# The mixer stage in column tiles with its order changed, and the first graph's x transposes ahead of its degrees

## Chip, cores and metric

One core of one Trainium2 chip. The metric is the device time of one execution in microseconds. The kernel before takes 1431.44 us, the median of three runs (1429.69 to 1431.56).

## The reference, cut to what the change touches

The whole network has four layers on x of 8 graphs x 1024 nodes x 128: a gated graph layer, a mixture of experts, an attention graph layer, and a layer that pools each graph into 64 slices, runs a small bidirectional state-space mixer over them and spreads the result back. All of it is fp32. The change touches the very start of the first layer and the mixer of the last:

```python
# first layer, per graph
norm = (sum(adj, -1) + 1e-6) ** -0.5
f_hom = adj @ ((layernorm(x) @ theta) * norm) * norm
# mixer: u is 64 slices x 512 of each graph, H = 8 heads of 64, state 64
zxbcdt = u @ in_w.T                      # z 512 | x 512, B 64, C 64 | dt 2*8
dt = softplus(dt + dt_bias)              # 8 forward, 8 backward
xBC = silu(causal_conv3(xBC))
dA = exp(-dt * exp(A_log))
y = forward_scan(dA, dt, B, C, x) + backward_scan(...)   # each shifted by one
y = y + x * (repeat(x @ fcD_w.T + D, 64))
yg = y * silu(z)
yg = yg * rsqrt(mean(yg ** 2) + 1e-5) * norm_w
out = yg @ out_w.T
```

## The kernel before, in words

Each engine has its own program, written out by hand, and semaphores order them. A stage is a block; a new block begins when every engine has ended the last one. The order of the work on an engine is that of its code.

*First graph (`front_stage`, L171).* SP loads X[0] and the adjacency of graph 0 in four pieces (`load_adj`, L382), then the weights, X[1], the adjacency of graph 1. ScalarE writes the normalised x (`normalise_in`, L827). TensorE does `degrees(0)` (L670: sums over the adjacency with a 128x32 weight of ones, four column tiles side by side), `degree_transposes(0)` (L680) and only then, behind `deg_ready`, `x_transposes(0)` (L624), because both use the PSUM tile TP. `transform(0)` (L645) multiplies by three weights. VectorE makes `deg`, then the layernorm sums of graph 1; GpSimd takes their power, then `norm` (L581); VectorE reads the transform with it (`read_transform`, L952).

*Mixer (`hydra_stage`, L2166).* The 8 x 64 slices of all graphs lie on 512 columns (ROWS_ALL); the 512 channels are KT = 4 tiles of 128 rows. One `project` (L2264) is four matmuls of 128x128 weights with 512 moving columns. In code order:
- TensorE: dt projection (a weight of 16 columns, L2270), B and C, four x tiles, z 0 and 1, four small transposes of dt (L2280), z 2 and 3, the products of C and B (G_, L2291), 16 transposes of x (L2300), the skip weights x @ fcD_w.T already repeated over each head (16 full products, L2307), the y products with `mix` (L2318), 16 output products and 4 column sums of the squares (L2325, L2331), 64 folds with the last weight into M (L2360).
- VectorE: softplus of dt on tiles of 16 x 512 (`tmp`, L2191, L2452 to L2470), the convolutions (`convolve`, L2422), gates of B, C and x (L2431), `spread` (L2440: dt as diagonal blocks), a scan of 2048 columns forward and one backward over the decays (L2487, L2492), the product of all 4096 decays with G_ (L2496), the sum `mix` (L2499), four skip products (L2505), and for each tile two additions of y (L2513) and the output gate (L2515). Gates of z lie between the scans.
- ScalarE: exp and ln of the softplus, the first tap of every convolution (`tap`, L2371), the tanh of x, z, B and C, copies out of PSUM, the squares.
- SP: stores dA (L2236) and loads it back broadcast as the decays (L2240). GpSimd: scales `outw` (L2249), zeroes the ends of the decays once they are in (L2252), copies fcD into the repeated skip weights (L2256), and takes the last power (L2260).

The stage behind it (`deslicing_stage`, L2530) begins with TensorE's product with M. Only two lines need quoting:

```python
DT_, BC_, G_ = K_[6], K_[4], K_[2]     # L2204
Z_ = [K_[7], K_[5], K_[0], K_[1]]      # L2206: z 2 and 3 take over the banks of x 0 and 1
```

## Time and profile before

| | |
|---|---|
| median of three runs | 1431.44 us |
| the profiled execution | 1430.97 us |
| its span, first to last instruction | 1429.2 us |
| TensorE busy | 1348.6 us |
| mixer, first product to the next stage's first | 1283.53 to 1366.95 us |
| start of the first degrees | 16.59 us |
| VectorE's first read of the transform | 30.56 us |

A row of a timeline gives the start, the time over which its instructions ran, the engine and line, and in brackets how long the engine sat idle before it and what released it. "128*32" is the shape of a matmul's weight, the second shape that of the moving tile. An fp32 matmul is two instructions, so a count is twice that of the code. PEld is the loading of a weight, PEclk the share of the full clock that TensorE was granted.

### The profile page before, as it was taken

To read this page: it belongs to the slowest core of one execution; us is meant where nothing else is said; L and a number is where in the kernel's file an instruction comes from. 1 tells how busy PE (TensorE), PEld (TensorE's weight loads), DVE (VectorE), ACT (ScalarE), POOL (GpSimd) and SP (SyncE) were. 2 spreads that over 40 slices of the span, in tenths; PEclk is the share of its full clock that TensorE was granted. 3 is DMA by queue.
4 is the path that set the end of the run, shared out by engine and by line. 5 is a ranking of instruction groups with operands and counts; after the bars stand their busy time and mean duration, and the time that the engine had idled before them with its cause. 6 is when DMAs were issued, how large, how long until landed. Compare 5 with 4: busy or idle time off the path is not lost. (4 is left out here: it accounts for less than half of the span.)

```text
span 1429.2 us, 27447 instructions
## 1 busy us (share of the span) xinstructions
PE 1348.6 (94%) x10127; PEld 808.1 (57%) x10127; DVE 970.7 (68%) x2153; ACT 792.0 (55%) x1327; POOL 570.9 (40%) x496
## 2 busy tenths in 40 slices
PE   4999999999999999986899999999998889999998
PEld 1455555668999999752233233333232567764498
DVE  2467887633333333457989999999995999948633
ACT  2466655643444444436677787777773768854100
POOL 2027776762555555301202323222151789951000
PEclk9999999999999999999999999999999999999999
DMA  9757747355888878554434533423422402004034
GB/s 313 269 177 265 284 153 231 116 183 153 251 244 247 251 242 248 170 169 153 137 99 132 163 97 119 126 90 105 129 80 59 132 15 60 1 10 87 1 106 133
DMA packets 199832, 214.37 MB, mean 150 GB/s; under 512 B 22677, under 2 KB 156309, under 8 KB 199700
## 3 DMA queue, kind: packets, MB, share of 16 engines
q1 hardware_dynamic: 191284, 195.24, 44.4%
q0 software_dynamic: 8416, 17.38, 3.4%
q8 instruction: 81, 1.33, 0.4%
q14 instruction: 51, 0.42, 0.1%
HBM read 170.51 MB, written 42.06 MB: 149 GB/s over the span
## 5 line engine op out<-in xcount | busy, mean ns | idle before, releaser
L1541 ACT ACTIVATE c_AH<-c_S 128x2048 f32<-128x2048 f32 x128 | 240.7, 1881 | 130.1 <-PE c_S L1406 129.8
L1575 DVE TENSOR_TENSOR c_AH<-c_AH,c_A 128x2048 f32<-128x2048 f32 x128 | 292.1, 2286 | 24.1 <-ACT c_AH L1541 20.6
L866 ACT ACTIVATE a_A<-a_DG,a_A 128x256 f32<-128x256 f32 (+2 forms) x202 | 94.8, 509 | 193.4 <-PE a_DG L724 192.2
L617 POOL DMA_INDIRECT ys<-a_A,a_targets x135 | 131.2, 972 | 143.6 <-DVE a_A L1079 125.1
L1364 POOL TENSOR_TENSOR c_raw<-c_deg,c_power 128x16 f32<-128x16 f32 x16 | 58.2, 3636 | 243.1 <-DVE c_deg L1632 243.1
L591 POOL DMA_INDIRECT rows<-a_S,a_slots x128 | 132.2, 1032 | 51.6 <-issue 51.3
L1433 PE MATMUL c_DG<-c_AH,c_ones 128*32 128x512 f32 x1024 | 137.3, 608 | 8.6 <-DVE c_AH L1575 8.6
L1406 PE MATMUL c_S<-c_Q,c_K 32*128 32x512 f32 x928 | 132.4, 640 | 5.1 <-ACT c_AH L1541 3.1
L1419 PE MATMUL c_YA<-c_AH,c_XT 128*32 128x512 f32 x1024 | 131.9, 593 | 0.3 <-DVE c_XT L1642 0.3
L694 PE MATMUL a_AG<-a_A,x 128*128 128x512 f32 x256 | 114.5, 596 | 0.0
L724 PE MATMUL a_DG<-a_A 128*128 128x256 f32 (+2 forms) x356 | 99.4, 403 | 1.9 <-DMA a_A<-xT_all 1.8
L737 PE MATMUL a_AG<-a_A 128*128 128x128 f32 x800 | 96.9, 275 | 0.0
L737 PEld LDWEIGHTS a_AG<-a_A 128*128 128x128 f32 x800 | 93.6, 192 | 4.4 <-issue 3.8
L737 PE MATMUL a_TP<-a_A 128*128 128x128 f32 x792 | 95.9, 276 | 0.0
L737 PEld LDWEIGHTS a_TP<-a_A 128*128 128x128 f32 x792 | 92.5, 192 | 3.3 <-issue 2.8
L1406 PEld LDWEIGHTS c_S<-c_Q,c_K 32*128 32x128 f32 x928 | 36.3, 183 | 82.3 <-ACT c_AH L1541 63.9
L724 PE MATMUL a_FG<-a_A 128*128 128x256 f32 (+2 forms) x324 | 82.1, 376 | 0.0
L694 PEld LDWEIGHTS a_AG<-a_A,x 128*128 128x128 f32 x256 | 47.5, 190 | 58.1 <-issue 56.0
L1433 PEld LDWEIGHTS c_DG<-c_AH,c_ones 128*32 128x32 f32 x1024 | 20.4, 108 | 106.1 <-issue 81.5
L1074 DVE TENSOR_TENSOR a_targets<-a_A,a_spare_rows 128x2 uint32<-128x2 f32 (+1 forms) x75 | 12.1, 161 | 93.9 <-PE a_AG L737 48.5
L1858 POOL TENSOR_TENSOR s_SW<-s_SW,s_top 128x512 f32<-128x512 f32 x64 | 66.9, 1045 | 21.0 <-DVE s_top L2044 20.6
L866 ACT ACTIVATE a_A<-a_FG,a_A 128x256 f32<-128x256 f32 (+2 forms) x162 | 71.9, 470 | 2.1 <-PE a_FG L724 2.1
(414 smaller groups left out, 2506.6 us busy)
## 6 DMA issues: line engine op xcount, KB each, us to landing
a_A<-in_dram SPq DMA_DIRECT2D x76, 578.0 KB, 5.1
a_A<-in_dram SPq DMA_DIRECT2D x32, 1024.0 KB, 10.0
c_A<-in_dram SPq DMA_DIRECT2D x128, 256.0 KB, 2.6
a_A<-rows SPq DMA_DIRECT2D x60, 130.0 KB
G<-ys SPq DMA_DIRECT2D x10, 512.0 KB, 5.1
a_X<-in_dram SPq DMA_DIRECT2D x8, 512.0 KB, 12.8
a_R<-in_dram SPq DMA_DIRECT2D x8, 512.0 KB, 4.8
stream<-a_R SPq DMA_DIRECT2D x8, 512.0 KB, 10.1
```

What stands on the lines that cost most here:

```text
L591: pool.indirect_dma_start(rows, bass.IndirectOffsetOnAxis(ap=slots[:, k, T * i + t:T * i + t + 1], axis=0), S[i % 3][k][:, t, :], None, bo ...
L617: pool.indirect_dma_start(ys, bass.IndirectOffsetOnAxis(ap=targets[g % NY][:, t:t + 1], axis=0), Y[g % NY][:, t, :], None, bounds_check=ys ...
L694: mm = pe.matmul(AG[:, half(h)], F[:, t, :], adj(i)[:, t, half(h)], start=(t == 0), stop=(t == T - 1))
L724: pe.matmul(up_bank(g, f)[:, 0:n], w_of(g)[:, f * P:(f + 1) * P], xT_of(g)[:, 0:n], start=True, stop=True).then_inc(up_psum, 1)
L737: mm = pe.matmul(YB[g % 2][:, t, :], hT[g % 2][:, f, t * P:(t + 1) * P], w_of(g)[:, F_N + FT + f * D:F_N + FT + (f + 1) * D], start=(f == ...
L866: act.activation(hT[g % 2][:, f, 0:size(g)], up_bank(g, f)[:, 0:size(g)], ACT.Gelu, bias=w_of(g)[:, F_N + f:F_N + f + 1]).then_inc(h_ready, 1)
L1406: mm = pe.matmul(S[:, h, :], keys[rows, t * P:(t + 1) * P], queries[rows, :], start=True, stop=True)
L1419: mm = pe.matmul(YA[h * HD:(h + 1) * HD, half, :], XT[:, t, h * HD:(h + 1) * HD], ah[:, h, :], start=(t == 0), stop=(t == T - 1))
L1433: mm = pe.matmul(DG[h * HD:(h + 1) * HD, :], ones[:, :], ah[:, h, :], start=(t == 0), stop=(t == T - 1))
L1541: act.activation(AH[g % UNITS][:, :, :], S[:, :, :], ACT.Sigmoid, scale=HD ** -0.5).then_inc(att_ready, 1)
L1575: dve.tensor_tensor(ah[:, :, :], ah[:, :, :], A[g % ADJ_BUFS][:, :].unsqueeze(1).to_broadcast([P, HEADS, HALF]), ALU.mult).then_inc(ah_dve, 1)
L1858: pool.tensor_tensor(SW[k][:, :, :], SW[k][:, :, :], top[n % 3][:, :].unsqueeze(2).to_broadcast([P, SH, G_N]), ALU.subtract).then_inc(cent ...
```

## The change

At the start, the x transposes and their copies go ahead of the degrees of graph 0; the degree transposes then wait for the copies. In the mixer:
- dt is projected in four column tiles: each block of 128 columns of `st` uses a 128x32 weight and lands on its own 32 partitions, so that the softplus works on 128 x 128. One transpose replaces four. dA is stored by four DMAs. `dtb` and `A` are loaded as 128 values by two DMAs where there were four (the host repeats them).
- TensorE's order: x 0 and 1, the dt transpose, x 2 and 3, the products of C and B, then the four z.
- ScalarE takes the tanh of B and C before the taps of x 1 to 3; VectorE alternates convolutions and gates, and has its z gates after each scan and `spread`. GpSimd scales `outw` only behind `dts`.
- ScalarE copies G_ to SBUF; GpSimd multiplies the forward decays by it, VectorE the backward ones.
- The skip weights are computed for the heads alone (four column tiles), copied, expanded by a mask of ones that GpSimd builds, and D is added by ScalarE; GpSimd multiplies them with x, behind `mix`.
- The sums of squares are taken in four column tiles, copied, and turned by four small products.

The diff, cut to its core and moved left by eight columns (the constant LANE is 32; declarations of semaphores and tiles are left out):

```diff
...
     def x_transposes(i):
         pe.wait_ge(xn_ready, i + 1)
-        pe.wait_ge(deg_ready, i + 1)
+        if i > 0:
+            pe.wait_ge(deg_ready, i + 1)
         for mm in transposes(pe, TP, xn, ident):
             mm.then_inc(xnT_psum, 1)
...
         if i >= 2:
             pe.wait_ge(dif_ready, i - 1)
         elif i == 1:
+            pe.wait_ge(deg_ready, 1)
+        else:
             pe.wait_ge(xnT_ready, NH)
         transposes(pe, TP, dpart[:, :].rearrange("p (t n) -> p t n", t=T), ident)[-1].then_inc(degT_psum, 1)
...
     pe.wait_ge(consts, 2)
+    x_transposes(0)
     degrees(0)
     degree_transposes(0)
     pe.wait_ge(w_loaded, 80)
     pe.wait_ge(consts, 14)
     for i in range(B):
-        x_transposes(i)
+        if i >= 1:
+            x_transposes(i)
...
     normalise_in(0)
+    copy_xnT(0)
     copy_dpart(0)
     for i in range(B):
-        copy_xnT(i)
+        if i >= 1:
+            copy_xnT(i)
...
-tmp = [M[0:DTS, k * ROWS_ALL:(k + 1) * ROWS_ALL] for k in range(6)]
+tmp = [M[:, k * P:(k + 1) * P] for k in range(6)]
 dA = tmp[5]
-dts = Z[KT - 1][0:DTS, :]
+dts = Z[KT - 1][:, 0:P]
...
-skipw = inz[:, :].rearrange("p (k c d) -> p k c d", k=KT, c=KT)
+scale_of = inz[:, :].rearrange("p (k r) -> p k r", k=KT)
+fcD_wide = sb("fcD_wide", [P, KT, LANE])
+expand = inx[:, half:half + INNER].rearrange("p (h d) -> p h d", h=SH)
+by_head = scale_of[:, KT - 1, :]
+gs, sq = sb("gs", [P, BP * G_N]), sb("sq", [P, P])
...
-DT_, BC_, G_ = K_[6], K_[4], K_[2]
+DT_, BC_, G_ = K_[6], K_[4], K_[4][:, 0:BP * G_N]
+HEADS_ = K_[7]
...
     sp.wait_ge(dA_ready, 1)
-    sp.dma_start(dA_rows, dA).then_inc(dA_stored, 16)
-    sp.wait_ge(dA_stored, 16)
+    for c in range(BP):
+        sp.dma_start(dA_rows[:, c * P:(c + 1) * P], dA[(c + 1) * LANE - DTS:(c + 1) * LANE, :]).then_inc(dA_stored, 16)
+    sp.wait_ge(dA_stored, 16 * BP)
...
+    pool.wait_ge(dts_ready, 1)
     pool.tensor_tensor(outw[:, :, :], outw[:, :, :], nw[:, :].unsqueeze(2).to_broadcast([P, KT, INNER]),
                        ALU.mult).then_inc(outw_ready, 1)
+    pool.wait_ge(x_psum, KT)
+    pool.memset(expand, 0.0).then_inc(wide_ready, 1)
+    for c in range(KT):
+        pool.wait_ge(wide_ready, 3 + c)
+        pool.affine_select(out=expand, in_=expand, compare_op=ALU.not_equal, fill=1.0, base=-c * LANE,
+                           pattern=[[-1, SH], [0, SP_]], channel_multiplier=1).then_inc(wide_ready, 1)
     pool.wait_ge(decay_loaded, 32)
     pool.memset(decay[:, 0:SH, :, 0:1], 0.0).then_inc(ends_ready, 1)
     pool.memset(decay[:, SH:DTS, :, G_N - 1:G_N], 0.0).then_inc(ends_ready, 1)
-    pool.wait_ge(z_psum, KT)
+    pool.wait_ge(gs_ready, 1)
+    pool.wait_ge(fw_ready, 1)
+    fw = decay[:, 0:SH, :, :]
+    pool.tensor_tensor(fw, fw, gs[:, :].rearrange("p (b l) -> p b l", b=BP).unsqueeze(1).to_broadcast(
+        [P, SH, BP, G_N]), ALU.mult).then_inc(fw_ready, 1)
+    pool.wait_ge(mix_ready, 1)
     for k in range(KT):
-        pool.tensor_copy(skipw[:, k, :, :].rearrange("p c (q d) -> p c q d", q=2),
-                         fcD[:, :, 2 * k:2 * k + 2].unsqueeze(3).to_broadcast([P, KT, 2, SP_])).then_inc(skip_w, 1)
+        pool.wait_ge(scale_ready, k + 1)
+        pool.tensor_tensor(XC[:, k, :], scale_of[:, k, :], XC[:, k, :], ALU.mult).then_inc(skip_ready, 1)
...
-    project(DT_[0:DTS, :], in_x, INNER + 2 * NS, DTS, dt_psum)
+    for k in range(KT):
+        for c in range(BP):
+            mm = pe.matmul(DT_[c * LANE:(c + 1) * LANE, 0:P], in_x[:, k, REST - LANE:REST], st[:, k, c * P:(c + 1) * P],
+                           start=(k == 0), stop=(k == KT - 1))
+    mm.then_inc(dt_psum, 1)
     project(BC_[:, :], in_x, INNER, 2 * NS, bc_psum)
-    for k in range(KT):
+    for k in range(2):
         project(X_[k][:, :], in_x, k * P, P, x_psum)
-    pe.wait_ge(z_loaded, 16 * KT)
-    for k in range(2):
-        project(Z_[k][:, :], in_z, k * P, P, z_psum)
-
     pe.wait_ge(dts_ready, 1)
-    for b in range(BP):
-        mm = pe.transpose(DT_[:, b * DTS:(b + 1) * DTS], dts[:, b * P:(b + 1) * P], ident[0:DTS, 0:DTS])
-    mm.then_inc(dttok_psum, 1)
+    pe.transpose(DT_[:, 0:P], dts, ident[:, :]).then_inc(dttok_psum, 1)
     for k in range(2, KT):
-        pe.wait_ge(x_conv, k - 1)
-        project(Z_[k][:, :], in_z, k * P, P, z_psum)
-
-    pe.wait_ge(x_conv, KT)
+        project(X_[k][:, :], in_x, k * P, P, x_psum)
+
     pe.wait_ge(bc_ready, 2)
     for b in range(B):
         cols = slice(b * G_N, (b + 1) * G_N)
...
         mm = pe.matmul(G_[q:q + G_N, b // 2 * G_N:(b // 2 + 1) * G_N], BC[0:NS, cols], Cm[:, cols],
                        start=True, stop=True)
     mm.then_inc(g_psum, 1)
+    pe.wait_ge(z_loaded, 16 * KT)
+    for k in range(KT):
+        if k >= 2:
+            pe.wait_ge(x_conv, k - 1)
+        project(Z_[k][:, :], in_z, k * P, P, z_psum)
+    pe.wait_ge(x_conv, KT)
+    pe.wait_ge(gs_ready, 1)
...
+    pe.wait_ge(wide_ready, KT + 3)
+    pe.wait_ge(z_ready, 1)
+    for c in range(KT):
+        mm = pe.matmul(HEADS_[c * LANE:(c + 1) * LANE, :], fcD_wide[:, c, :], XC[:, c, :], start=True, stop=True)
+    mm.then_inc(heads_psum, 1)
+    pe.wait_ge(heads_ready, 1)
     for k in range(KT):
         pe.wait_ge(z_ready, k + 1)
-        pe.wait_ge(skip_w, k + 1)
-        for c in range(KT):
-            mm = pe.matmul(Z_[k][:, :], skipw[:, k, c, :], XC[:, c, :], start=(c == 0), stop=(c == KT - 1))
-        mm.then_inc(fcd_psum, 1)
+        pe.matmul(Z_[k][:, :], expand[:, 2 * k:2 * k + 2, :].rearrange("p h d -> p (h d)"), by_head,
+                  start=True, stop=True).then_inc(fcd_psum, 1)
...
     def sum_part(k):
         pe.wait_ge(squared, k + 1)
-        mm = pe.matmul(SUM_[:, :], ones[:, :], Z[k], start=(k == 0), stop=(k == KT - 1))
+        for c in range(BP):
+            mm = pe.matmul(SUM_[c * LANE:(c + 1) * LANE, 0:P], ones[:, :], Z[k][:, c * P:(c + 1) * P],
+                           start=(k == 0), stop=(k == KT - 1))
         if k == KT - 1:
             mm.then_inc(sum_psum, 1)
+
+    def sum_transposes():
+        by_lane = ident[:, :].rearrange("p (c z) -> p c z", z=LANE)[:, :, 0]
+        pe.wait_ge(sq_ready, 1)
+        for q in range(2):
+            for s in range(2):
+                mm = pe.matmul(SUM_[s * G_N:(s + 1) * G_N, P + q * BP:P + (q + 1) * BP], sq[:, q * G_N:(q + 1) * G_N], by_lane,
+                               start=True, stop=True)
+        mm.then_inc(sumT_psum, 1)
...
     for j in range(KT):
+        if j == 2:
+            sum_transposes()
...
     act.activation(dA, dts, ACT.Exp, scale=A[:, :]).then_inc(dA_ready, 1)
+    act.wait_ge(bc_conv, 1)
+    act.activation(TH[1][:, :], BC[:, :], ACT.Tanh).then_inc(bc_tanh, 1)
     for k in range(1, KT):
         tap(XC[:, k, :], X_[k][:, :], k, x_psum, k + 1)
-    act.wait_ge(bc_conv, 1)
-    act.activation(TH[1][:, :], BC[:, :], ACT.Tanh).then_inc(bc_tanh, 1)
...
+    act.wait_ge(g_psum, 1)
+    act.activation(gs[:, :], G_, ACT.Copy).then_inc(gs_ready, 1)
...
+    act.wait_ge(heads_psum, 1)
+    act.activation(by_head, HEADS_[:, :], ACT.Copy).then_inc(heads_ready, 1)
+    for k in range(KT):
+        act.wait_ge(fcd_psum, k + 1)
+        act.activation(scale_of[:, k, :], Z_[k][:, :], ACT.Identity, bias=Dc[:, k:k + 1]).then_inc(scale_ready, 1)
...
+    act.wait_ge(sum_psum, 1)
+    act.activation(sq[:, :], SUM_[:, 0:P], ACT.Copy).then_inc(sq_ready, 1)
...
+    def gate_x(k):
+        dve.wait_ge(x_tanh, k + 1)
+        gate(XC[:, k, :], XC[:, k, :], TH[k % 2][:, :], x_ready)
+
     for k in range(KT):
         dve.wait_ge(first_tap, k + 2)
         convolve(XC[:, k, :], X_[k][:, :], cw[:, k, :], x_conv)
-    dve.wait_ge(bc_tanh, 1)
-    gate(BC[0:NS, :], BC[0:NS, :], TH[1][0:NS, :], bc_ready)
-    gate(Cm[:, :], BC[NS:2 * NS, :], TH[1][NS:2 * NS, :], bc_ready)
-    for k in range(KT):
-        dve.wait_ge(x_tanh, k + 1)
-        gate(XC[:, k, :], XC[:, k, :], TH[k % 2][:, :], x_ready)
+        if k == 0:
+            dve.wait_ge(bc_tanh, 1)
+            gate(BC[0:NS, :], BC[0:NS, :], TH[1][0:NS, :], bc_ready)
+            gate(Cm[:, :], BC[NS:2 * NS, :], TH[1][NS:2 * NS, :], bc_ready)
+        else:
+            gate_x(k - 1)
     dve.wait_ge(dttok_psum, 1)
+    dve.wait_ge(x_psum, KT)
     spread(0)
+    gate_x(KT - 1)
+    dve.wait_ge(source_read, 1)
+    dve.wait_ge(ends_ready, 2)
+    dve.tensor_tensor_scan(M[:, 0:half], M[:, 0:half], source, 0.0, ALU.mult, ALU.add).then_inc(fw_ready, 1)
+    dve.wait_ge(fw_ready, 1)
+    spread(SH)
     gate_z(0)
     gate_z(1)
-    dve.wait_ge(source_read, 1)
-    dve.wait_ge(ends_ready, 2)
-    link(dve.tensor_tensor_scan(M[:, 0:half], M[:, 0:half], source, 0.0, ALU.mult, ALU.add))
-    spread(SH)
-    gate_z(2)
-    gate_z(3)
     dve.wait_ge(source_read, 2)
     link(dve.tensor_tensor_scan(M[:, half:2 * half][:, ::-1], M[:, half:2 * half][:, ::-1], source[:, ::-1], 0.0,
                                 ALU.mult, ALU.add))
-    dve.wait_ge(g_psum, 1)
-    g_all = G_[:, 0:BP * G_N].rearrange("p (b l) -> p b l", b=BP).unsqueeze(1).to_broadcast([P, DTS, BP, G_N])
-    link(dve.tensor_tensor(decay, decay, g_all, ALU.mult))
+    gate_z(2)
+    gate_z(3)
+    dve.wait_ge(gs_ready, 1)
+    fw, bw = decay[:, 0:SH, :, :], decay[:, SH:DTS, :, :]
+    dve.tensor_tensor(bw, bw, gs[:, :].rearrange("p (b l) -> p b l", b=BP).unsqueeze(1).to_broadcast(
+        [P, SH, BP, G_N]), ALU.mult).then_inc(bw_ready, 1)
+    dve.wait_ge(bw_ready, 1)
+    dve.wait_ge(fw_ready, 2)
     by_hb = lambda a, lo, hi: a.rearrange("p h b l -> p (h b) l")[:, :, lo:hi]
-    fw, bw = decay[:, 0:SH, :, :], decay[:, SH:DTS, :, :]
     dve.tensor_tensor(by_hb(mix, 1, G_N - 1), by_hb(fw, 0, G_N - 2), by_hb(bw, 2, G_N), ALU.add)
     dve.tensor_copy(by_hb(mix, 0, 1), by_hb(bw, 1, 2))
     dve.tensor_copy(by_hb(mix, G_N - 1, G_N), by_hb(fw, G_N - 2, G_N - 1)).then_inc(mix_ready, 1)
 
-    dve.wait_ge(fcd_psum, KT)
-    for k in range(KT):
-        dve.scalar_tensor_tensor(out=XC[:, k, :], in0=Z_[k][:, :], scalar=Dc[:, k:k + 1], in1=XC[:, k, :],
-                                 op0=ALU.add, op1=ALU.mult).then_inc(skip_ready, 1)
...
-    dve.wait_ge(sum_psum, 1)
-    sq = TH[0][:, :]
-    link(dve.tensor_tensor(by_graph(sq), by_graph(SUM_[:, :]), diag[:, :].unsqueeze(1).to_broadcast([P, B, G_N]), ALU.mult))
-    link(dve.tensor_reduce(m2[:, :], by_graph(sq), AX.X, ALU.add))
-    dve.tensor_scalar(m2[:, :], m2[:, :], 1.0 / INNER, 1e-5, ALU.mult, ALU.add).then_inc(var_ready, 1)
+    dve.wait_ge(sumT_psum, 1)
+    dve.tensor_scalar(m2[:, :].rearrange("p (c q) -> p q c", q=2),
+                      SUM_[:, P:P + 2 * BP].rearrange("p (q c) -> p q c", q=2),
+                      1.0 / INNER, 1e-5, ALU.mult, ALU.add).then_inc(var_ready, 1)
...
```

## Rows read from the trace of the kernel before

**Rows 1.** The page, busy time, share and instructions of each engine.
```profile
PE 1348.6 (94%) x10127; PEld 808.1 (57%) x10127; DVE 970.7 (68%) x2153; ACT 792.0 (55%) x1327; POOL 570.9 (40%) x496
```

**Rows 2.** Timeline of the mixer, TensorE: start us, us, engine, line, operation.
```profile
1283.53 20.96 PE L2266 MATMUL h_K<-ST,h_inx 128*16 128x512 f32 x48 [0.95 <-PEq L1768]
...
1321.64 13.90 PE L2307 MATMUL h_K<-h_XC,h_inz 128*128 128x512 f32 x32
1335.47 2.74 PE L2318 MATMUL h_K<-h_inx,ST 64*64 64x64 f32 x128
...
1341.14 9.71 PE L2325 MATMUL h_K<-h_XC,h_outw 128*128 128x512 f32 x22 [0.20 <-DVE h_XC L2515]
...
1358.40 7.21 PE L2360 MATMUL h_K<-Wc,h_inz 64*64 64x128 f32 x128 [0.69 <-ACT h_inz L2408]
```

**Rows 3.** The same timeline, VectorE.
```profile
1294.05 3.34 DVE L2466 RECIPROCAL M<-M 16x512 f32<-16x512 f32 x1
...
1299.56 0.68 DVE L2470 SCALAR_TENSOR_TENSOR h_late_z<-M 16x512 f32<-16x512 f32 x1
...
1303.12 0.73 DVE L2425 SCALAR_TENSOR_TENSOR h_XC<-h_K,h_cw,h_XC 128x504 f32<-128x504 f32 x1
...
1308.19 2.87 DVE L2431 SCALAR_TENSOR_TENSOR h_XC<-xnT,h_XC 128x512 f32<-128x512 f32 x4
1311.74 2.29 DVE L2441 TENSOR_TENSOR h_inx<-h_K,h_diag 128x2048 f32<-128x2048 f32 x1 [0.69 <-PE h_K L2280]
...
1315.27 4.42 DVE L2487 TENSOR_TENSOR_SCAN M<-M,h_inx 128x2048 f32<-128x2048 f32 x1
...
1327.58 4.42 DVE L2496 TENSOR_TENSOR M<-M,h_K 128x4096 f32<-128x4096 f32 x1
1332.04 2.23 DVE L2499 TENSOR_TENSOR h_inx<-M 128x1984 f32<-128x1984 f32 x1
...
1335.58 2.73 DVE L2505 SCALAR_TENSOR_TENSOR h_XC<-h_K,h_Dc,h_XC 128x512 f32<-128x512 f32 x4 [1.11 <-PE h_K L2307]
1338.22 0.75 DVE L2513 TENSOR_TENSOR h_XC<-h_K,h_XC 128x256 f32<-128x256 f32 x2
```

**Rows 4.** The same timeline: SP's decay loads, ScalarE's last tap, GpSimd's release.
```profile
1302.62 4.47 SPq L2240 DMA_DIRECT2D M<-dA_rows  x2
...
1304.53 0.78 ACT L2373 ACTIVATE h_XC<-h_K,h_cb,h_cw 128x512 f32<-128x512 f32 x1 [2.21 <-PE h_K L2266]
...
1314.96 0.15 POOL L2252 MEMSET M<- 128x32 f32 x1 [21.25 <-DMA M<-dA_rows]
```

**Rows 5.** GpSimd: groups of instructions (busy us, mean ns, idle), and one copy's timeline.
```profile
L1858 POOL TENSOR_TENSOR s_SW<-s_SW,s_top 128x512 f32<-128x512 f32 x64 | 66.9, 1045 | 21.0 <-DVE s_top L2044 20.6
...
L2256 POOL COPY h_inz<-h_fcD 128x512 f32<-128x512 f32 x4 | 2.9, 778 | 3.7 <-PE h_K L2266 3.7
...
1318.84 1.27 POOL L2256 COPY h_inz<-h_fcD 128x512 f32<-128x512 f32 x1 [3.67 <-PE h_K L2266]
```

**Rows 6.** Timeline of the attention stage, TensorE: weights of 128x32.
```profile
768.14 0.62 PE L1466 MATMUL c_M<-W,xnT 128*32 128x128 f32 x16
768.58 1.04 PE L1419 MATMUL c_YA<-c_AH,c_XT 128*32 128x512 f32 x8
```

**Rows 7.** Slicing stage: TensorE's timeline; a window (busy, PEclk, DMA share, GB/s).
```profile
1167.97 1.01 PE L101 MATMUL s_TP<-ident,x 128*128 128x128 f32 x4 [2.25 <-issue]
...
1168.00:1168.50 0.50, 0.50 (x3) 0.50 (x4) 0.50 (x2) 0.36 (x1) 0.50 (x2) 0.57 0.00 0
```

**Rows 8.** Timeline of the first graph.
```profile
10.79 3.18 ACT L831 ACTIVATE a_xn<-a_X,a_shift,a_irstd 128x128 f32<-128x128 f32 x8 [7.27 <-DVE a_shift L943]
...
16.59 5.90 PE L677 MATMUL a_DG<-a_A,Wc 128*32 128x512 f32 x32 [16.59 <-DMA a_A<-in_dram]
...
30.56 0.35 DVE L957 TENSOR_SCALAR x<-a_DG,a_norm 128x128 f32<-128x128 f32 x1 [1.38 <-POOL a_norm L583]
...
41.12 3.64 PE L677 MATMUL a_DG<-a_A,Wc 128*32 128x512 f32 x32
```

More of the change, by code:

```diff
@@ L2132 @@
 REST = INNER + 2 * NS + DTS
+LANE = 32
 class HydraWeights:
@@ L2153, in load @@
             sp.dma_start(in_x[:, k, :], in_wT[k * P:(k + 1) * P, INNER:IN_PROJ]).then_inc(self.x_loaded, 16)
-        for h in range(2):
-            sp.dma_start(self.dtb[h * SH:(h + 1) * SH, :], col(dt_bias)).then_inc(self.small_loaded, 16)
-            sp.dma_start(self.A[h * SH:(h + 1) * SH, :], col(A_log)).then_inc(self.small_loaded, 16)
+        sp.dma_start(self.dtb[:, :], col(dt_bias)).then_inc(self.small_loaded, 16)
+        sp.dma_start(self.A[:, :], col(A_log)).then_inc(self.small_loaded, 16)
         sp.dma_start(self.cw[:, :, :], conv_w.rearrange("(k p) t -> p k t", p=P)).then_inc(self.small_loaded, 16)
@@ L2180, in hydra_stage @@
         foldw = Wc[:, :].rearrange("p (k d) -> p k d", k=KT)
-        power, ones = sb("power", [P, B]), sb("ones", [P, P])
+        power, ones = sb("power", [P, B]), sb("ones", [P, LANE])
         diag = sb("diag", [P, G_N])
@@ L2246, in _ @@
             pool.memset(ones[:, :], 1.0).then_inc(consts, 1)
+            pool.memset(fcD_wide[:, :, :], 0.0).then_inc(wide_ready, 1)
             pool.wait_ge(small_loaded, 16 * SMALL)
+            pool.wait_ge(wide_ready, 1)
+            pool.tensor_copy(fcD_wide[:, :, 0:SH], fcD[:, :, :]).then_inc(wide_ready, 1)
             pool.wait_ge(later, 32)
+            pool.wait_ge(dts_ready, 1)
             pool.tensor_tensor(outw[:, :, :], outw[:, :, :], nw[:, :].unsqueeze(2).to_broadcast([P, KT, INNER]),
                                ALU.mult).then_inc(outw_ready, 1)
+            pool.wait_ge(x_psum, KT)
[4 more added lines that the diff above has]
+                                   pattern=[[-1, SH], [0, SP_]], channel_multiplier=1).then_inc(wide_ready, 1)
             pool.wait_ge(decay_loaded, 32)
@@ L2440, in spread @@
             def spread(at):
-                dve.tensor_tensor(by_row(source), DT_[:, 0:BP * DTS].rearrange("p (b j) -> p j b", j=DTS)[:, at:at + SH, :].unsqueeze(
+                at += LANE - DTS
+                dve.tensor_tensor(by_row(source), DT_[:, 0:BP * LANE].rearrange("p (b j) -> p j b", j=LANE)[:, at:at + SH, :].unsqueeze(
                     3).to_broadcast([P, SH, BP, G_N]), diag[:, :].unsqueeze(1).unsqueeze(1).to_broadcast([P, SH, BP, G_N]),
@@ L2654, in laid_out @@
         h("conv_b").reshape(KT + 1, P).T,
-        h("dt_bias"), h("A_log"), by_tile(np.repeat(h("D"), SP_)), h("fcD_w").T, by_tile(h("norm_w")), h("out_w").T,
+        np.tile(h("dt_bias"), P // SH), np.tile(h("A_log"), P // SH), by_tile(np.repeat(h("D"), SP_)), h("fcD_w").T, by_tile(h("norm_w")), h("out_w").T,
         a["L1_ffn_out_w"].T, a["L1_ffn_out_b"],
```

11 lines of the change are left out of this document (7 added, 4 removed).

## The prediction

> **What bounds the kernel now.** The page comes first: TensorE is busy 94% of the span [rows 1], so what counts in each stage is what TensorE does or waits for. The change touches two stretches. The timeline of the mixer, 1283.5 to 1366.9 us, shows TensorE in one piece from 1283.53 to 1335.5 (projections, transposes, the 32 passes of the skip weights), then the y products until 1338.2, a wait for VectorE's gated tiles until the second one at 1341.14, the output products with the four sums, and the folds into M [rows 2]. A "pass" is one record; an fp32 matmul has two. A 512-column pass at full width costs 13.90 / 32 = 0.43 us. VectorE beside it ends the sum of `mix` at 1334.27 and its two end copies 0.2 later, 1334.47 [rows 3]; the skip passes end at 1335.54 [rows 2]. So two chains arrive together: TensorE's queue of full-width work, and VectorE's queue of gates, two scans and the products with g. A change must shorten both, and this one does. At the start of the kernel TensorE waits for the adjacency until 16.59 and then VectorE for GpSimd's `norm` until 30.56 [rows 8].
>
> **Mixer, part by part.** *Step projection.* Before: 8 passes at 0.43 = 3.4 us. After: 32 passes of 128 columns into four column tiles. The nearest row is a 128x32 weight with 128 columns: 16 passes start at 768.14 and the next product at 768.58, 0.028 a pass [rows 6], so 0.9 us, with the first result's latency 1.1. TensorE is 2.3 us ahead from here.
> *Step chain on VectorE and ScalarE.* Tiles of 16x512 become 128x128, a quarter of the columns; the reciprocal of 3.34 becomes about 1.0, four operations of 0.68 some 0.3 each. `dts` is written at 1300.24 now [rows 3]; with the 2.3 of the projection, 2.3 of the reciprocal, 1.5 of the four and about 1 of the shorter rest it comes at about 1293. It matters for its transpose and for the decays alone. The decays' round trip through DRAM: from the loads' issue at 1302.62 to GpSimd's release at 1314.96 is 12.3 us [rows 4]. There are four stores where one was; with dA at 1294.0, 1.4 us for four issues and 1.6 to land, the decays are there at 1309.3 (bound: four landings one after another, 1312.7).
> *New order on VectorE.* It is four taps, then tanh, on ScalarE. VectorE's first x gate now stands behind convolution 1 and before convolution 2, but its tanh stands behind all taps on ScalarE, and the last tap is released by the last x projection, 1304.53 now [rows 4], 1302.2 after. Tap 0.78 and tanh 0.62 put the first gate at 1303.65; queued behind it on VectorE are two convolutions, the source and both scans. VectorE idles there some 5 us and nothing earlier counts. From there: four x gates 2.87, two convolutions of two operations at 0.73 = 2.9, two sources at 2.29 = 4.6, two scans 8.84, four z gates at an x gate's 0.72 = 2.9, the g product on the backward half only (half of 4.42, 2.2), the sum 2.23 and the two copies 0.2 [rows 3]: 26.7, with 0.3 of links 27.0, so `mix` at 1330.65 against 1334.47. The scan starts at 1311.8, after the decays (slack 2.5; if all four landings are serial the scan is 0.9 late).
> *Forward product on GpSimd.* 2048 elements a partition are four times a product of 512 at 1.045 [rows 5], 4.2 us: 1316.3 to 1320.5, hidden by the source, the z gates and the second scan, needed at 1328; without that cover it would cost its 4.2.
> *Skip weights.* 32 passes (13.9 us) become 8 passes of column tiles for the heads (512 columns each, 0.9 at the degrees' 3.64 / 32 [rows 8]), a ScalarE copy and 8 full passes, 3.4 us. But TensorE cannot start them early: ScalarE's copies of the transposes stand behind its z tanhs, and tanh 2 and 3 wait for z gates 0 and 1, now behind the first scan (1318.6 to 1320). TensorE idles from 1317.7 to 1321.1, does the rest of the transposes, the heads and the expansions until 1327.2, and idles to 1330.65. What is late next is `mix`.
> *Scale on ScalarE, products on GpSimd.* Removed from VectorE: four products, 2.73 us between 1335.58 and 1338.2 [rows 3]. Added: four GpSimd products of 128x512, 1.045 each [rows 5], behind `mix`: first at 1331.7, before the y products' half (1330.65 + 1.5 = 1332.15 [rows 2]). VectorE then adds and gates, 0.75 + 0.7 a tile; the second gated tile, which really starts the output products, comes at 1332.15 + 2.9 = 1335.05, against 1341.14: **6.1 us earlier**.
> *Output block.* From then on only TensorE counts. The four full-width sums (8 passes, 3.4 us) become 32 narrow ones, 0.9 to 1.1, and 8 small passes that turn them, 0.3; the copy between lies under two output products. That is 2.1 more: **8.2 us** in all by the time the folds start (1358.40 [rows 2]). The folds, the rstd power and the copies are unchanged; two VectorE operations ahead of the power go, so it stays hidden under the last output products.
>
> **What is taken back.** Three costs have no row of their own.
> Clock: after an idle time of 2.25 us the granted clock was 0.57 and then 0.5 [rows 7], the 1.2 GHz level. The two idle times above are 3.4 us each, so it will fall, most likely in the first. Bounds: 0 (the slow passes are the expansions, which have 3.4 us of slack) and 3.0 (the slack gone and the y products twice as long, 2.7 more). I take 0.9, nearer the first, because a slow first burst fills the second idle time.
> GpSimd beside VectorE: a GpSimd copy whose mean is 0.78 took 1.27 when it began 0.85 us before the end of a scan [rows 3, 5]. So they disturb each other. GpSimd's third skip product is due at 1332.85, VectorE's first output gate, which reads two SBUF tiles, at 1332.9. Bounds: 0 (GpSimd alone gives way) and 1.5 (the gate waits 1.0 for product three, the next 0.4 for product four). I take the middle, 0.7. The Trainium skill, page "SBUF — State Buffer", section "Who interferes with whom", says that a VectorE instruction with two SBUF inputs and a GpSimd instruction that reads SBUF exclude each other for the whole instruction, whoever came first; the row agrees for GpSimd as the loser, and no row shows VectorE losing. By that rule this term is 1.5 and not 0.7.
> Building the expansion mask: a memset and four selects on 512 columns lie at 1302 to 1306, beside the first x gate; 0 to 0.7 by a 1.045 us product [rows 5]; I take 0.3, with the forward product's edge against the second scan in it.
> Mixer: 8.2 - 0.9 - 0.7 - 0.3 = **6.3 us gained**.
>
> **First graph.** x transposes move ahead of the degrees; no instruction or DMA is added, and neither SP's nor GpSimd's queue is touched. xn is ready at 13.97 [rows 8], the adjacency at 16.59, and 8 slow transposes need about 2.1 (twice the 1.06 they take now), so they fit the wait. They leave the stretch after the degrees, but there they were hidden: VectorE reads the transform only when `norm` is there, 30.56 [rows 8], four transforms having long ended. So the move itself is worth nothing. What can be worth something is the clock: the degrees' 32 passes take 5.90 here and 3.64 in the next graph [rows 8], so TensorE began at the low level. Work from 14.0 on may let it rise earlier. Bounds 0 and 2.3 (all of the difference); I take **1.0**, a little under half. The stats, powers and `norm` behind the degrees move with them. The Trainium skill, "TensorE: Matmul & The Clock Gate", section "Part 4: PE-mode transpose", says that transposes do not count as busy for the clock; no row here decides it, and by that rule this part is 0.
>
> **Sum.** 6.3 + 1.0 = 7.3. The profiled execution took 1430.97 (span 1429.2 and 1.8 around it), which gives 1423.7; it lies 0.47 under the median of 1431.44, so the forecast is **1424.1 us**.
>
> **Rivals.** (a) All terms kind: no clock loss, no exclusion, all of the start: 8.2 + 2.3 = 10.5, 1420.9. The first idle time speaks against it. Chance 0.12. (b) The transposes do not raise the clock: only the mixer gains, 6.3, 1425.1. For it: 2.1 us of slow transposes is little work. Chance 0.3, inside the range. (c) The exclusion decides: VectorE's two-input gates wait for GpSimd at each output tile and at the mask, and the clock falls before the y products. 8.2 - 1.5 - 3.0 - 0.7 = 3.0 and nothing at the start: 1428.4. For it: both idle times. Chance 0.13; within it lies the little that ends under 0.2%. (d) The other side: the column tiles of 128 columns do not overlap. A pass of this form lasts 0.27 us as a record [rows 6]; with the four tiles one after another, the 64 passes of 128 columns would cost some 0.19 each (a quarter of 0.43 for the columns, the rest half of what a record shows beyond them): 12.2 us against 1.8, 10.4 worse, 1434.5. It decides from 0.14 us a pass (7.3 / 64 + 0.028), at the step projection and the sums. The pace of rows 6 speaks against it. Chance 0.04. (e) The decays or a wait I have misplaced take back all but 2 us: 1429.4. Chance 0.06. The forecast itself has the remaining 0.35.
>
> The range is 1420.8 to 1428.6: it takes in (a), (b) and (c), and leaves out (d), (e) and the edges. 0.2%, 2.9 us, is about what a measurement of this kernel can tell from no change. Under 1428.5 counts as faster: 0.89; the same, from (e) and the tail of (c): 0.07; slower: 0.04.
>
> **What would show it.** `dts` near 1293 and the decays before 1311; VectorE idle about 5 us before its first x gate; `mix` at 1330 to 1331, less whatever the start gave; the output products running from 1335 to 1349.5; folds starting 8 us sooner less the three terms; a granted clock of 0.5 somewhere in 1319 to 1327; the first degrees under 5.9 us. The prediction is wrong if the narrow passes take over 0.1 us, if the scan waits for the decays, or if the mixer after it is not at least 4 us shorter.

## The result, and the profile after

The changed kernel takes 1424.13 us, the median of 14 runs (1419.01 to 1427.95), against 1430.49 for the kernel before in 14 runs beside it (1426.41 to 1435.53). The ratio is 0.9955 [0.9945, 0.9965], so 6.4 us faster (5.0 to 7.9), where 7.3 was forecast. The profiled execution took 1424.89 with a span of 1423.2, 6.0 under the span before.

The page's busy times, which answer to [rows 1]:

```profile
span 1423.2 us, 27538 instructions
...
PE 1337.1 (94%) x10164; PEld 803.7 (56%) x10164; DVE 962.5 (68%) x2147; ACT 795.4 (56%) x1334; POOL 582.6 (41%) x504
```

TensorE is busy 11.5 us less, and the span is only 6.0 shorter. The timeline of the mixer, TensorE, answers to [rows 2]:

```profile
1285.05 1.08 PE L2303 MATMUL h_K<-ST,h_inx 128*32 128x128 f32 x32 [0.95 <-PEq L1775]
...
1321.59 1.15 PE L2334 MATMUL h_K<-ident,h_XC 128*128 128x128 f32 x8 [2.57 <-ACT ST L2455]
...
1324.44 1.98 PE L2345 MATMUL h_K<-h_inz,h_inx 128*128 128x512 f32 x4 [0.72 <-ACT h_inz L2457]
...
1331.86 2.74 PE L2356 MATMUL h_K<-h_inx,ST 64*64 64x64 f32 x128 [3.29 <-DVE h_inx L2571]
...
1336.76 9.71 PE L2363 MATMUL h_K<-h_XC,h_outw 128*128 128x512 f32 x22 [0.49 <-DVE h_XC L2581]
1346.39 0.64 PE L2370 MATMUL h_K<-carry,h_ones 128*32 128x128 f32 x16
1346.86 0.62 PE L2370 MATMUL h_K<-h_late_z,h_ones 128*32 128x128 f32 x16
...
1349.32 0.40 PE L2380 MATMUL h_K<-ident,h_sq 128*64 128x4 f32 x8
...
1352.32 7.20 PE L2411 MATMUL h_K<-Wc,h_inz 64*64 64x128 f32 x128 [0.69 <-ACT h_inz L2468]
```

The reader sees the narrow passes at the pace of [rows 6], the two idle times that were foreseen (2.57 and 3.29), and `mix` releasing the y products. The mixer now starts at 1285.05 and not 1283.53, so times are compared from its start:

| from the mixer's first product, us | before | after | earlier |
|---|---|---|---|
| `dts` written | 16.7 | 9.8 | 6.9 |
| decays released by GpSimd | 31.4 | 25.7 | 5.7 |
| `mix` with its copies done | 50.9 | 46.8 | 4.2 |
| y products start | 51.9 | 46.8 | 5.1 |
| second output tile starts | 57.6 | 51.7 | 5.9 |
| folds start | 74.9 | 67.3 | 7.6 |
| next stage | 83.4 | 75.8 | 7.6 |

The same stretch on VectorE, which answers to [rows 3]:

```profile
1292.55 0.95 DVE L2527 RECIPROCAL M<-M 128x128 f32<-128x128 f32 x1
...
1296.27 3.55 DVE L2491 SCALAR_TENSOR_TENSOR x<-xnT,x 64x512 f32<-64x512 f32 x2
...
1304.97 0.69 DVE L2491 SCALAR_TENSOR_TENSOR h_XC<-xnT,h_XC 128x512 f32<-128x512 f32 x1 [3.60 <-ACT xnT L2443]
...
1312.42 4.42 DVE L2552 TENSOR_TENSOR_SCAN M<-M,h_inx 128x2048 f32<-128x2048 f32 x1
...
1320.27 5.54 DVE L2558 TENSOR_TENSOR_SCAN M<-M,h_inx 128x2048 f32<-128x2048 f32 x1
1325.85 1.28 DVE L2491 SCALAR_TENSOR_TENSOR h_late_z<-xnT,h_K 128x512 f32<-128x512 f32 x2
...
1334.34 0.69 DVE L2581 SCALAR_TENSOR_TENSOR h_XC<-h_XC,carry 128x512 f32<-128x512 f32 x1
...
1335.73 0.97 DVE L2581 SCALAR_TENSOR_TENSOR h_XC<-h_XC,carry 128x512 f32<-128x512 f32 x1
```

And on GpSimd, which answers to [rows 4, 5]:

```profile
1294.96 3.60 POOL L2269 TENSOR_TENSOR h_outw<-h_outw,h_nw 128x2048 f32<-128x2048 f32 x1 [9.28 <-DVE h_late_z L2531]
...
1310.79 0.15 POOL L2278 MEMSET M<- 128x32 f32 x1 [2.59 <-DMA M<-dA_rows]
...
1316.99 4.54 POOL L2283 TENSOR_TENSOR M<-M,h_gs 128x2048 f32<-128x2048 f32 x1 [5.99 <-DVE M L2552]
1331.89 5.95 POOL L2288 TENSOR_TENSOR h_XC<-h_inz,h_XC 128x512 f32<-128x512 f32 x4 [10.36 <-DVE h_inx L2571]
```

The two engines do disturb each other. GpSimd's forward product ends at 1321.53, 1.26 after the second scan began at 1320.27, and that scan takes 5.54 where the first took 4.42: it lost 1.12, as if it had stood still until GpSimd was done. The two gates of B and C take 3.55 beside the scaling of `outw`, where they took 1.39 before. The second output gate takes 0.97 and not 0.69. GpSimd's four products take 5.95 together: the two that meet no gate 1.27 each, which is the product's own length here and more than the 1.045 of [rows 5], the two that meet one 1.81 and 1.72.

TensorE in the first graph, which answers to [rows 8]:

```profile
14.00 1.94 PE L101 MATMUL a_TP<-ident,a_xn 128*128 128x128 f32 x8 [14.00 <-ACT a_xn L836]
16.41 5.10 PE L678 MATMUL a_DG<-a_A,Wc 128*32 128x512 f32 x32 [0.47 <-DMA a_A<-in_dram]
...
23.17 1.46 PE L656 MATMUL a_DG<-a_W,xnT 128*128 128x384 f32 x4
...
30.51 2.93 PE L656 MATMUL a_DG<-a_W,xnT 128*128 128x384 f32 x4 [4.59 <-ACT a_H L829]
33.23 2.77 PE L656 MATMUL a_FG<-a_W,xnT 128*128 128x384 f32 x4
35.79 7.38 PE L697 MATMUL a_AG<-a_A,x 128*128 128x512 f32 x16
```

The same stretch before; behind the degree transposes the idle time lies in three pieces, 0.58, 0.83 and 1.88:

```profile
24.88 1.06 PE L101 MATMUL a_TP<-ident,a_xn 128*128 128x128 f32 x8 [0.58 <-DVE a_deg L950]
26.77 1.53 PE L655 MATMUL a_DG<-a_W,xnT 128*128 128x384 f32 x4 [0.83 <-ACT xnT L806]
...
31.47 1.56 PE L655 MATMUL a_DG<-a_W,xnT 128*128 128x384 f32 x4 [1.88 <-ACT a_H L824]
...
34.16 7.03 PE L694 MATMUL a_AG<-a_A,x 128*128 128x512 f32 x16
```

Windows of 2 us after; the third value from the end is PEclk:

```profile
28.00:30.00 2.00, 0.00 (x0) 0.00 (x0) 0.57 (x3) 0.00 (x0) 1.56 (x1) 0.91 1.05 364
30.00:32.00 2.00, 1.49 (x3) 0.89 (x4) 1.51 (x7) 1.11 (x4) 0.00 (x0) 0.50 1.22 182
```

`norm` is read 1.0 earlier (29.60), but the first aggregation starts 1.6 **later**: transforms 4 to 7 run at half clock, 5.7 us in sum and not 3.0. From there to the mixer nothing is changed, and it takes 1249.3 in this profile and 1249.4 before. So in this pair of profiles the span's 6.0 is 7.6 from the mixer less 1.6 from the first graph; the stretch between is not always so equal (see the last section).

The first degrees take 5.10 and not 5.90. That this too is the clock is read from the passes and not from PEclk, which reads 1.00 from 16.5 to 22.5 in both profiles: in the profile before, a pass lasts 1.06 at first and 0.59 at the end. The first passes that are shorter than 1.06 start at 20.83 before and at 18.97 after.

### The profile page after: what moved, and what is told of

The parts are those of the page before. It is cut to its first block and busy times, and to the rows that moved or that the text cites. A ratio compares the mean times of both kernels' runs of the same rounds, so it can differ in the third digit from the quotient of the medians.

```text
span 1423.2 us, 27538 instructions
## 1 busy us (share of the span) xinstructions
PE 1337.1 (94%) x10164; PEld 803.7 (56%) x10164; DVE 962.5 (68%) x2147; ACT 795.4 (56%) x1334; POOL 582.6 (41%) x504
## 5 line engine op out<-in xcount | busy, mean ns | idle before, releaser
L1582 DVE TENSOR_TENSOR c_AH<-c_AH,c_A 128x2048 f32<-128x2048 f32 x128 | 291.9, 2285 | 24.5 <-ACT c_AH L1548 16.5
L1865 POOL TENSOR_TENSOR s_SW<-s_SW,s_top 128x512 f32<-128x512 f32 x64 | 67.1, 1049 | 21.0 <-DVE s_top L2051 20.5
```

What stands on the lines that cost most here:

```text
L1582: dve.tensor_tensor(ah[:, :, :], ah[:, :, :], A[g % ADJ_BUFS][:, :].unsqueeze(1).to_broadcast([P, HEADS, HALF]), ALU.mult).then_inc(ah_dve, 1)
L1865: pool.tensor_tensor(SW[k][:, :, :], SW[k][:, :, :], top[n % 3][:, :].unsqueeze(2).to_broadcast([P, SH, G_N]), ALU.subtract).then_inc(cent ...
```

## The experiments

Ten kernels. Where no ratio is given there was one run, and the rows decide. The kernel before, run beside them three times, had medians of 1430.16, 1430.25 and 1429.95.

**1 and 2, the two parts alone.** The first is the kernel before with the first graph's part, the second the kernel after without it:

```diff
             pe.wait_ge(consts, 2)
+            x_transposes(0)
             degrees(0)
...
-            for i in range(B):
-                x_transposes(i)
+            for i in range(B):
+                if i >= 1:
+                    x_transposes(i)
```

> The kernel before with the change's first-graph part alone (x transposes of graph 0 ahead of its degrees). Theory: the move opens an idle time of 4.6 us on TensorE between the first four transforms and the norm, the granted clock falls to 0.5 in it, and the first aggregation starts about 1.5 us later than in the kernel before although the degrees end 0.8 sooner: 0 to 2 us slower in all, same within what can be told. Rival (my prediction's term): 1.0 us faster, with the first aggregation about 1 us earlier, at 33.2.

> The change without its first-graph part. Theory: the mixer carries all of the gain, 7.6 us from its first product to the next stage's first (75.8 against 83.4), and nothing is lost at the start, so this is 7 to 8 us faster than the kernel before and 1 to 2 faster than the whole change. Rival (the start gains 1.0): this is 1 us slower than the whole change, 6.4 under the kernel before.

The first graph's part alone: 1431.03 (12 runs), ratio 1.0009 [0.9993, 1.0024]. The mixer's part alone: 1423.69 (8 runs), 0.9953 [0.9935, 0.9970]. So the gain is the mixer's. The first part's interval runs from a gain of 1.0 us to a loss of 3.4, so the median alone does not tell its sign; the rows do. Its profile repeats the loss (TensorE, first graph, the move alone):

```profile
31.41 2.93 PE L656 MATMUL a_DG<-a_W,xnT 128*128 128x384 f32 x4 [4.59 <-ACT a_H L829]
...
35.66 7.03 PE L697 MATMUL a_AG<-a_A,x 128*128 128x512 f32 x16
```

In the five profiles with the moved transposes and nothing else changed there (after and experiments 1, 6, 7, 8) the aggregation starts at 35.17 to 36.13, mean 35.6; in the two without them, at 34.16 and 34.00. The mean loss is 1.5: transforms 4 to 7 take 1.4 to 2.6 longer from their start to the aggregation, as the low level lasts longer or shorter, and they start 0.6 earlier in the mean (1.5 in experiment 6, 0.06 here, where the degrees took 5.73).

The mixer of the second experiment is 76.96 long, 1.1 more than after. The timeline of its TensorE:

```profile
1319.87 1.15 PE L2327 MATMUL h_K<-ident,h_XC 128*128 128x128 f32 x8 [2.57 <-ACT ST L2448]
1320.95 1.57 PE L2333 MATMUL h_K<-h_XC,h_fcD_wide 128*32 128x512 f32 x8
1323.22 6.16 PE L2338 MATMUL h_K<-h_inz,h_inx 128*128 128x512 f32 x8 [0.70 <-ACT h_inz L2450]
1330.15 2.74 PE L2349 MATMUL h_K<-h_inx,ST 64*64 64x64 f32 x128 [0.77 <-DVE h_inx L2564]
```

And of its VectorE:

```profile
1332.62 1.82 DVE L2574 SCALAR_TENSOR_TENSOR h_XC<-h_XC,carry 128x512 f32<-128x512 f32 x1
```

Here the clock fell after the idle time of 2.57, which in the profile of after it did not. That cost nothing: the slow passes, the heads' and the expansions', end before `mix`, and the y products start 46.8 after the mixer's start, as in after. The 1.1 is the first output gate, 1.82 and not 0.69, beside the same GpSimd products.

**3, a filler in the idle time of the first graph.** Five products of 128x512 that nothing reads, ahead of transform 4:

```diff
+                        if i == 0 and t == 4:
+                            for _ in range(5):
+                                pe.matmul(AG[:, half(0)], xnT[:, 0:P], xnT[:, half(0)], start=True, stop=True)
```

> The whole change, and TensorE multiplies five products of 128x512 that nobody reads into the aggregation's PSUM tile in the idle time after the first four transforms (4.3 us of 4.6). Theory of the clock: it stays at the full level through 30 to 37, transforms 4 to 7 take 2.9 us and not 5.4, the first aggregation starts near 33.3 and not 35.8, and the whole is about 2.5 us faster than the change. Rival (the later start comes from something else, such as the adjacency's DMA or VectorE): the aggregation still starts at 35.8.

1420.78 (6 runs), ratio 0.9934 [0.9911, 0.9956]. TensorE, first graph:

```profile
26.28 4.46 PE L657 MATMUL a_AG<-xnT 128*128 128x512 f32 x10
31.04 1.56 PE L659 MATMUL a_DG<-a_W,xnT 128*128 128x384 f32 x4 [0.31 <-ACT a_H L832]
...
33.72 7.03 PE L700 MATMUL a_AG<-a_A,x 128*128 128x512 f32 x16
```

Work that is thrown away makes the transforms take 3.0 again and brings the aggregation 2.07 forward. This shows the cause: it is the clock, and it falls because TensorE is idle.

**4 and 5, a shorter wait in its place.** In the fourth, GpSimd makes graph 0's `norm` ahead of the power for graph 1's layernorm. The fifth keeps that and lets VectorE read graph 0's transform before it casts index tables and makes graph 1's shift:

```diff
-            n1.power(pool, power, 1, 1)
...
             norm_power(0)
+            n1.power(pool, power, 1, 1)
```

```diff
             stats_in(1)
+            read_transform(0)
...
-                read_transform(i)
+                if i >= 1:
+                    read_transform(i)
```

> The whole change, with GpSimd's norm of graph 0 ahead of its rstd of graph 1, so that the first norm is there at about 25.6 and not 29.6. Theory: VectorE then reads the first transform when it is free, at about 28.3, 1.3 sooner, and TensorE's idle time falls from 4.6 to some 3.3 us; if the clock survives that, the first aggregation starts near 32, 3.8 sooner than in the change; if it falls as before, 1.3 sooner. Rival (the wait for norm is not the one that ends last): no move of the aggregation.

> The whole change, with GpSimd's first norm ahead of its rstd of graph 1, and VectorE reading the first transform right behind the layernorm sums of graph 1 (before its constants and graph 1's shift). Theory: the read starts near 27, 2.6 us sooner than in the change; TensorE's idle time after the first four transforms falls from 4.6 to about 1.5 us and the clock cannot fall in it, so the first aggregation starts near 30.8 instead of 35.8, and the whole is 4 to 5 us faster than the change, if nothing later (the adjacency of graph 1, graph 1's normalised x) is waited for. Rival (the first graph has cover further on, a DMA): the aggregation is early and the degrees of graph 1 take the time back.

The fourth: 1421.49 (7 runs), 0.9942 [0.9920, 0.9964]. GpSimd ends `norm` at 26.19 and not 29.56, but VectorE reads the transform at 28.84, only 0.8 earlier, since graph 1's shift stands ahead of the read and waits for the other power. TensorE, first graph:

```profile
29.75 1.79 PE L656 MATMUL a_DG<-a_W,xnT 128*128 128x384 f32 x4 [3.15 <-ACT a_H L829]
```

The idle time is 3.15, the clock falls all the same, and the aggregation starts at 33.89. Before, the three pieces came to 3.29 together and the clock stayed; so far as one profile can tell, it is the one long piece that counts and not the sum. The fifth: 1417.12 (4 runs), 0.9909 [0.9893, 0.9926]. Its first graph, TensorE:

```profile
26.87 1.56 PE L656 MATMUL a_DG<-a_W,xnT 128*128 128x384 f32 x4 [1.11 <-ACT a_H L829]
...
29.56 7.03 PE L697 MATMUL a_AG<-a_A,x 128*128 128x512 f32 x16
```

The read is issued at 25.96, the idle time is 1.11 and the clock stays. The aggregation is 6.2 ahead of after and 4.6 ahead of before: the read no longer stands behind other work. How much of this the early read would bring without the moved transposes, no run shows.

**6, the column sums at full width again** in the kernel after.

```diff
-                for c in range(BP):
-                    mm = pe.matmul(SUM_[c * LANE:(c + 1) * LANE, 0:P], ones[:, :], Z[k][:, c * P:(c + 1) * P],
-                                   start=(k == 0), stop=(k == KT - 1))
+                mm = pe.matmul(SUM_[:, :], ones[:, :], Z[k], start=(k == 0), stop=(k == KT - 1))
```

> The whole change with the sums of squares as before (full-width weight of ones, 512 columns, VectorE's product and reduction). Theory: TensorE's stretch from the second gated tile to the folds is 2.1 us longer (17.7 against 15.6), so the mixer lasts 77.9. Rival (the narrow sums cost about what the wide ones did): under 0.5 us.

1425.44. From the second output tile to the folds it is 17.27, as before (17.26), and 15.56 in after: the narrow sums are worth 1.7, not 2.1. The clock fell here as in experiment 2, over the heads' products and the expansions alone, and the y products were again not late.

**7, skip products of tiles 0 and 1 back on VectorE**, GpSimd keeping two:

```diff
-            for k in range(KT):
-                pool.wait_ge(scale_ready, k + 1)
+            for k in range(2, KT):
+                pool.wait_ge(scale_ready, k - 1)
...
+            for k in range(2):
+                ins = dve.scalar_tensor_tensor(out=XC[:, k, :], in0=Z_[k][:, :], scalar=Dc[:, k:k + 1], in1=XC[:, k, :],
+                                               op0=ALU.add, op1=ALU.mult)
...
```

> The whole change, with the skip products of tiles 0 and 1 on VectorE out of PSUM as before (0.74 each), in its wait for the y products, and only tiles 2 and 3 on GpSimd. Theory of exclusion: no output gate is then beside a GpSimd product except perhaps the first, the gates take 0.69 and not 0.97, and the second gated tile comes 0.3 to 0.5 us after less time from mix (4.6 against 4.95). Rival (the gates are long for another reason): they stay at 0.97.

1422.22. All four output gates take 0.69, so the stretching of the gates is GpSimd's doing; its two products, which meet no gate, take 2.50 together. But the clock fell before the y products:

```profile
1328.01 4.57 PE L2356 MATMUL h_K<-h_inx,ST 64*64 64x64 f32 x128 [3.29 <-DVE h_inx L2571]
```

From there to the folds it is 21.65, against 20.46 in after and 21.60 in experiment 4, which has the same fall and all four products on GpSimd. With the y products slow, the gates are no longer on the path.

**8, the forward product with g back on VectorE**, one product of 4096:

```diff
-            fw = decay[:, 0:SH, :, :]
-            pool.tensor_tensor(fw, fw, gs[:, :].rearrange("p (b l) -> p b l", b=BP).unsqueeze(1).to_broadcast(
-                [P, SH, BP, G_N]), ALU.mult).then_inc(fw_ready, 1)
...
```

> The whole change, with the product of forward and backward decays with g on VectorE in one operation (GpSimd does none). Theory of exclusion: the second scan goes from 5.54 back to 4.42 us because nothing on GpSimd holds it up, the product takes 4.4 to 4.5 and not 2.3, so mix is 1.1 later in all. Rival (the scan is long for another reason, as its place in the order): it stays at 5.5 and mix is 2.2 later.

1420.45. Its VectorE:

```profile
1313.68 4.42 DVE L2553 TENSOR_TENSOR_SCAN M<-M,h_inx 128x2048 f32<-128x2048 f32 x1
...
1319.33 4.42 DVE L2559 TENSOR_TENSOR M<-M,h_gs 128x4096 f32<-128x4096 f32 x1
```

Without GpSimd beside it the scan is back at 4.42, which shows whose doing the 1.12 was. The y products start 47.8 after the mixer's start against 46.8: the product on GpSimd saves VectorE 2.1, gives 1.1 back at the scan, and is worth 1.0. The total below after's is no gain of this edit, since the unchanged stages were 6 us shorter in this profile (see the last section).

**9 and 10, towards a better kernel.** The ninth is experiments 5 and 7 together. The tenth adds unread products, two ahead of the third group of x transposes and three ahead of the y products:

```diff
+            def idle_products(count):
+                for _ in range(count):
+                    pe.matmul(K_[2][:, :], ident[:, :], inx[:, half:half + INNER], start=True, stop=True)
...
+                if b == 2:
+                    pe.wait_ge(wide_ready, KT + 3)
+                    idle_products(2)
...
+            idle_products(3)
```

> The early read of the first graph (as in the run of that name) and the skip products of tiles 0 and 1 on VectorE together. Theory: the gates take 0.69 each, the second output product pair is not waited for, and the mixer is 0.3 to 0.6 us shorter than the change's where the clock stays up in it (75.2 to 75.5), 1 to 1.2 longer where it falls after the expansions; the whole is 0.3 to 0.6 us faster than the early read alone, near 1416.7. Rival: the start of the output products is set by the y products alone and nothing is gained.

> The same, and TensorE multiplies products of 128x512 that nobody reads in the mixer's two idle times: two before the third x transposes and three before the y products (1.7 of 2.6 us and 2.6 of 3.3 us). Theory of the clock: it stays at the full level through the mixer, the y products take 2.74 us and not 4.57, the mixer lasts 75.2 to 75.5 in this profile, and the median is 0.5 to 1 us under the run without them, since the clock fell in the mixer in four of nine profiles with the new mixer (five others kept it or nearly so). Rival (the fall does not depend on what TensorE does here, or the products delay what they stand before): no gain, or up to 0.9 us slower.

(That text counts nine profiles of the new mixer; there were eight, and experiment 9 made nine. The count stands in the next section.) The ninth: 1416.78 (6 runs), 0.9905 [0.9879, 0.9930], no better than the fifth; its clock fell before the y products. The tenth: **1414.58** (6 runs), 0.9887 [0.9863, 0.9911], the fastest kernel here. TensorE in its mixer:

```profile
1310.40 1.88 PE L2334 MATMUL h_K<-h_inx,ident 128*128 128x512 f32 x4
1313.13 1.15 PE L2343 MATMUL h_K<-ident,h_XC 128*128 128x128 f32 x8 [0.85 <-ACT ST L2465]
...
1319.96 2.74 PE L2334 MATMUL h_K<-h_inx,ident 128*128 128x512 f32 x6
1323.42 2.74 PE L2366 MATMUL h_K<-h_inx,ST 64*64 64x64 f32 x128 [0.71 <-DVE h_inx L2581]
```

From y products to folds it is 20.17, 1.4 under the ninth and 0.3 under after, where the clock had stayed by luck. The intervals of the ninth and tenth overlap, so the medians do not show that the tenth beats the ninth. The rows speak for it, but they are one profile, and two of the nine without idle products kept the clock through both idle times too. That both beat before and after is shown by the ratios.

## Why the prediction was right, and where it was not

The time was right (1424.1 forecast, 1424.13 measured), and so close by luck. Two errors have opposite signs: the mixer gained 7.6 and not 6.3, and the first graph cost 1.6 in the profile and did not give 1.0. The gain of 6.4 is 0.9 short of the 7.3 forecast, and the three runs that the forecast started from (1431.44) lay 0.95 above the median of all 14 (1430.49), which hides it. The mixer's part is sound: 8.2 without the three costs, 0.3 more for an earlier `mix`, 0.5 less up to the second output tile and 0.4 less for the sums are the 7.6. Over the five profiles with the mixer as changed (after, 2, 3, 4, 5) it lasts 75.8 to 77.0, mean 76.3, against 83.4 and 83.7 in the two with the old one: 7.2 gained.

- **Failed step: the first graph, "so the move itself is worth nothing" and the 1.0 for the clock.** The 1.0 itself came in the profile of after, where `norm` was read 1.0 earlier, and 0.6 of it in the mean of the five: the degrees took 4.31 to 5.73, mean 5.15, in the ten profiles with transposes ahead of them and 5.90 and 5.77 without. What failed is the costing at nothing. The cover was named rightly (the wait for `norm`), but not what the work did in it. With the x transposes gone from there, transforms 0 to 3 run 3.6 earlier, three short idle times become one of 4.59, and the clock that falls in it costs 2.6 on the four transforms behind (5.28 from their start to the aggregation, 2.69 before), which are on the path. Experiment 3 shows that cause. The lower bound of 0 was wrong: nothing excluded a loss, and [rows 7] showed a fall after 2.25 already. The Trainium skill, "TensorE: Matmul & The Clock Gate", section "Part 4: PE-mode transpose", says that transposes do not count as busy for the clock in the same way; taken strictly, the ten shorter degrees speak against it at this place, with two profiles on the other side. The loss was decided elsewhere, by the clock behind the wait.
- **Step projection, chain on VectorE:** 1.08 for 1.1; reciprocal 0.95 for 1.0; `dts` 6.9 earlier for 7.2. Decays 25.7 after the start for 25.8; the scan did not wait for them.
- **New order on VectorE:** first x gate 19.9 after the start for 20.1, but VectorE idled 3.6 and not 5 before it, as the B and C gates took 3.55. `mix` came at 46.8 for 47.1. Within that, two errors offset each other: the scan lost 1.1, and the rest was 1.3 shorter than summed. Gates that follow each other start every 0.6 (two z gates are one row of 1.28, not twice 0.72), and I had added whole records.
- **Skip weights:** both idle times as foreseen, 2.57 and 3.29 for 3.4 each. `mix` was the last to arrive, as said.
- **Output gates:** the second output tile came 4.9 after the y products' start for 4.4: 0.3 of that is the stretched gate.
- **Narrow sums:** 1.7 for 2.1. The passes took 1.02 (1346.39 to 1347.41) and their turning only 0.33 of pace; in experiment 6 the full-width sums took 3.43 (1345.16 to 1348.59), so these alone give 2.1. The 0.4 that is missing lies in the output products around them: the eight passes behind the sums take 3.9 without the turning (1347.41 to 1351.63 less 0.33) where experiment 6 has 3.6, and the group ahead of the sums 9.63 for 9.55.
- **Clock, 0.9 taken:** 0 in this profile. In nine profiles with this mixer and no idle products in it, the clock fell in seven: in three (experiments 2, 3, 6) after the first idle time, which cost nothing, and in four (4, 7, 8, 9) before the y products, which then took 4.57, with 21.5 to 21.7 to the folds and not 20.5. So it costs 1.1 in four of nine, 0.5 in the mean, and that after kept the clock was luck. The upper bound of 3.0 was too high: slow y products hide gates that otherwise wait.
- **GpSimd beside VectorE, 0.7 and 0.3 taken:** the exclusion has both sides losing. In after it cost 1.1 at the scan and 0.3 at the gate. I had the scan's edge in the 0.3, and it was the largest part. The product on GpSimd was priced too low as well: 1.27 alone, not 1.045. In this profile the scan and the second gate waited for a GpSimd instruction that had begun before them, and experiments 8 and 7 removed the one and the other. The Trainium skill, "SBUF — State Buffer", section "Who interferes with whom", says that a VectorE instruction with two SBUF inputs contends with a GpSimd instruction that reads SBUF, and that the order of issue decides who blocks. The trace agrees. The mask cost nothing that a row shows.

Of the rivals, (c) named both mechanisms, but no gate waited at the mask, the fall before the y products came in four profiles of nine and not in after, and its prices were too high. (b) was nearer than the forecast on what the start is worth, and has the shorter degrees against its reason; (d) is refuted by 0.03 a pass, (a) by the first graph, and (e) by a mixer in which every wait stands where it was put.

## What to carry to other kernels

Before moving work out of a wait, list the idle times that TensorE is left with: joined into one they can halve the clock of what follows, and that work is on the path. Where such a wait cannot be shortened, a few products that nothing reads can hold the clock, as in experiment 3; better is to pull the releasing read ahead of work nobody waits for, as in experiment 5. A VectorE instruction with two SBUF inputs paid here for a GpSimd instruction that was still running when it started (1.12 on the scan, 0.28 and once 1.13 on a gate), so the handover is to be placed on VectorE's reads of PSUM or in its idle time.
